# Phase projections in slots 14 to 21 and their tanh in the gelu session of a pipelined decoder kernel

## The chip, the core and the metric

The kernel runs on one core of a Trainium2 chip. The core has a matrix engine (TensorE, PE), a vector engine (VectorE, DVE), an activation engine (ScalarE, ACT), a general engine (GpSimd, POOL) and a queue engine that only starts DMA transfers here (SyncE, SP). Each runs its own instruction stream in order; semaphores tie the streams together. The metric is the device time of one launch in microseconds.

## The reference

A decoder block over 8 batches of 512 tokens, width 256, 16 heads of 16, in fp32, with a LayerNorm behind each of three parts:

```python
q_phi = pi * tanh(x @ Wq_phi.T); k_phi = pi * tanh(x @ Wk_phi.T)      # part 1: self attention
q_amp = rms(softplus(x @ Wq_amp.T)); k_amp = rms(softplus(x @ Wk_amp.T))
scores = (q_amp*cos(q_phi)) . (k_amp*cos(k_phi)) + (q_amp*sin(q_phi)) . (k_amp*sin(k_phi))
x = layernorm(x + softmax(causal(scores / 4 * exp(scale))) @ v @ Wo.T)
# part 2: cross attention on ctx, difference of two softmaxes, rms over each head
x = layernorm(x + rms((softmax(s1) - lam * softmax(s2)) @ v2) @ W_o)
# part 3: the 384 of 512 tokens with the highest router score go through gelu(x @ w_block)
x = layernorm(x + where(selected, gelu(x @ w_block), x))
```

The change concerns the phases of part 1: `x @ Wq_phi.T`, `x @ Wk_phi.T`, and the tanh of both. Sine and cosine of them are made from the sines of the whole and of the half angle.

## The kernel before

The kernel is a software pipeline over the batches. It runs in turns, t = -2 to 8, and a turn has 64 slots. In turn t four batches are worked on at once: X = batch t has its 64 groups of cross-attention scores, one per slot; T = batch t - 1 its tail (output projection, second LayerNorm, routing, the FFN and its gelu, third LayerNorm); A = batch t + 1 its self attention (four runs of five groups, from slots 1, 6, 19 and 24 on), first LayerNorm and the projections for cross attention; P = batch t + 2 the projections of self attention: amplitudes, phases, values, and the sines. In turns -2 and -1 there is no X and no T, in turn 0 no T; from turn 7 on there is no P.

The order of the work is written out by hand. Tables at the file's head give the slot of each step, and each engine's `body` goes through the slots and, inside a slot, through its steps in a fixed order. No scheduler moves anything.

What the change and the prediction touch:

- *Phase projections.* PE multiplies a block of 128 tokens by `w_phi` (queries and keys side by side, 512 columns) into a bank of `psM`: four matmuls with half the block's features each (`phases` to `project_block` to `project`; all projections through it have line 1437). There are four blocks, at the slots of `PHI = {27: 0, 30: 1, 33: 2, 36: 3}`. DVE copies each to SBUF (`phase_arguments`, line 944, event `phi_sb`). The amplitudes are at slots 26, 29, 32 and 35, the values `v1` at 41 and 42.
- *psM.* The tile has two banks that all projections and transposes share in turns, in the order in which they stand in the program. PE may write a bank when the use two places earlier has been emptied (`claim`, table built by `Banks` from `slot_uses`); other engines empty them: DVE lines 944, 1018, 1020, 1030, 1048, 1109, ACT lines 760, 792, 800, 810.
- *The sines' session.* ACT has one activation table loaded at a time; `table(...)` (line 706) loads another. At slot 40 `phases` on ACT loads the table `sin_tanh`, takes the tanh of the phases in two halves of 1024 columns (line 772), the sine (776), the sine of the half angle (779), and loads `exp_ln` again. DVE makes the cosines of it (lines 950 and 952) behind the copy of v1 (958), and POOL rotates the amplitudes (600, 602).
- *The gelu session.* At slot 23 `gelu` on ACT loads `gelu_tanh`, takes gelu of the two halves of the FFN (line 792) and loads `exp_ln` again. It is run where the turn has a T.
- *The tail's steps in slots 14 to 25.* Slot 14: statistics of the second LayerNorm (DVE 907, POOL 639); slot 17: `route_scores` (DVE 1127); slot 18: transposes `x2T` on PE, emptied by DVE at line 1109; slot 20: score row; slot 22: FFN.

Exps of cross scores are ACT line 740, of self scores 732; cross scores PE line 1572, cross values 1589, self scores 1539, self values 1554, transposes 1448, Q2 and K2 projections 1506.

Of the kernel before, what the change touches and what calls it, by code (L numbers as in the profile page):

```python
# [3 lines left out]

# [44 lines left out]
SELF_START = (1, 6, 19, 24)  # L49
SELF_AT = {start + g: q * GROUPS1 + g for q, start in enumerate(SELF_START) for g in range(GROUPS1)}  # L50
SELF_VALUES = {start + d: (q, kbs) for q, start in enumerate(SELF_START) for d, kbs in ((3, (0,)), (5, (1, 3)), (6, (2,)))}
SELF_EVAC = {start + 7: q for q, start in enumerate(SELF_START)}
SELF_BACK = {start + 8: q for q, start in enumerate(SELF_START)}
CROSS_EVAC = {8 * q + 10: q for q in range(QUADS2 - 1)}
CROSS_BACK = {8 * q + 11: q for q in range(QUADS2 - 1)}


# [4 lines left out]
K2_LATE, Q2_LATE, V2_LATE = {6: 0, 16: 1}, {20: 0, 24: 1}, 9  # L62
SPLIT1_LATE, T1_LATE = each(7, 2), each(11, 2)
K2_EARLY, Q2_EARLY, V2_EARLY = {41: 0, 42: 1}, {45: 0, 51: 1}, 38
AMP, PHI, V1 = each(26, 3), {27: 0, 30: 1, 33: 2, 36: 3}, (41, 42)
RS_AT, TRIG_AT, ROTATE_AT = 40, 40, 41
SPLIT1_EARLY, T1_EARLY = each(47, 3), each(49, 3)
SCANS = (0, 2, 4, 5, 7, 8, 10, 12, 13, 16, 17, 19, 21, 23, 25, 26, 28, 29, 31, 33, 35, 36, 38, 39, 43, 45, 48, 52, 54, 57, 60, 62)
assert len(SCANS) == 2 * H
LAST_BACK, MEAN_AT, RMS_AT, ATT2_AT, WO2_AT = 3, 7, 8, 10, (12, 13)  # L70
NORM2_AT, ROUTE_AT, X2T_AT, SROW_AT, FFN_AT, GELU_AT = 14, 17, 18, 20, 22, 23
RANK_AT, SELECT_AT, OUT_AT = {21: (0,), 22: (1,), 23: (2,), 24: (3,)}, 24, {25: (0,), 27: (1,), 28: (2,), 30: (3,)}
STATS3_AT, NORM3_AT = 31, 33
ATT1_AT, WO1_AT, NORM1_AT, X1_AT, X1T_AT = 34, (36, 37), 39, 40, 42


def slot_uses(n):

    uses = []
    if n in T1_LATE:  # L80
        uses += [("A", ("qT1", 1, T1_LATE[n]), [("q1_stacked", TB + T1_LATE[n])]),
                 ("A", ("kT1", 1, T1_LATE[n]), [("k1_stacked", TB + T1_LATE[n])])]
    if n in T1_EARLY:
        uses += [("P", ("qT1", 0, T1_EARLY[n]), [("q1_stacked", T1_EARLY[n])]),
                 ("P", ("kT1", 0, T1_EARLY[n]), [("k1_stacked", T1_EARLY[n])])]
    if n == LAST_BACK:
        uses += [("T", ("o2T", QUADS2 - 1), [("o2_sb", QUADS2 - 1)])]
    if n in CROSS_BACK:
        uses += [("X", ("o2T", CROSS_BACK[n]), [("o2_sb", CROSS_BACK[n])])]
    if n in SELF_BACK:  # L90
        uses += [("A", ("o1T", SELF_BACK[n]), [("att1", SELF_BACK[n])])]
    if n == ATT2_AT:
        uses += [("T", ("attT2", c), [("attT2_sb", c)]) for c in range(DC)]
    if n == X2T_AT:
        uses += [("T", ("x2T", c), [("x2T_sb", c)]) for c in range(DC)]
    if n == SROW_AT:
        uses += [("T", ("srow", p), [("srow_sb", p)]) for p in range(2)]
    if n == ATT1_AT:
        uses += [("A", ("attT1", c), [("attT1_sb", c)]) for c in range(DC)]
    if n in WO2_AT:  # L100
        uses += [("T", ("wo2", WO2_AT.index(n)), [("y2", WO2_AT.index(n))])]
    if n == FFN_AT:
        uses += [("T", ("ffn", p), [("h_g", p)]) for p in range(2)]
    if n in K2_LATE:
# [24 lines left out]
def slot_jobs(n):  # L129

    jobs = []
    if n in K2_LATE:
        jobs += [("X", ("k2", 1, K2_LATE[n]))]
    if n in Q2_LATE:
        jobs += [("X", ("q2", 1, Q2_LATE[n]))]
    if n in SPLIT1_LATE:
        jobs += [("A", (name, 1, SPLIT1_LATE[n])) for name in ("qT1", "kT1")]
    if n in K2_EARLY:
        jobs += [("A", ("k2", 0, K2_EARLY[n]))]
    if n in Q2_EARLY:  # L140
# [84 lines left out]
class Banks:  # L225


    def __init__(self):
# [3 lines left out]
        for turn in MAIN:  # L232
            for n in range(SLOTS):
                for stage, use, events in slot_uses(n):
# [6 lines left out]
                for stage, use in slot_jobs(n):  # L241
# [26 lines left out]
def build(nc, t):  # L268
# [4 lines left out]
    with ExitStack() as ctx:  # L273
# [165 lines left out]
        def _(sp_):  # L439
# [72 lines left out]
            for turn in MAIN:  # L512
                T, X, A, P_ = turn.T, turn.X, turn.A, turn.P
                for n in range(SLOTS):
                    if X is not None and n - 2 in K2_LATE:
                        stack2(X, "k2", 1, K2_LATE[n - 2])
                    if X is not None and n - 2 in Q2_LATE:
                        stack2(X, "q2", 1, Q2_LATE[n - 2])
                    if A is not None and n - 2 in K2_EARLY:
                        stack2(A, "k2", 0, K2_EARLY[n - 2])  # L520
                    if A is not None and n - 2 in Q2_EARLY:
                        stack2(A, "q2", 0, Q2_EARLY[n - 2])
                    if X is not None and n in K2_LATE:
# [1281 lines left out]
```

## Time and profile before

| | us |
|---|---|
| median of three runs | 1459.86 (1456.0 to 1460.28) |
| the profiled execution's own time | 1457.09 |
| its span in the trace | 1455.5 |
| PE busy | 1186.8 (82%) |
| ACT busy | 898.8 (62%) |
| DVE busy | 892.4 (61%) |
| POOL busy | 458.0 (31%) |
| steady turn (turns 1 to 5), each | 166.0 |

Times in the rows below are microseconds. A timeline's row gives the start, the duration, the engine, the line, the operation, the tile written and those read, the shapes and the number of instructions that the row joins; in brackets stand the idle time of the engine ahead of it and what ended it. Turn -2 begins at 0, turn -1 at 59.7, turn 0 at 157.6, and turns 1 to 5 at 311.5, 477.5, 643.5, 809.5 and 975.5. Ends of matmuls are modelled.

### The profile page before, as it was taken

Reading aid. Unit: us, or ns where it says so; the run is one execution under the profiler, and the core shown is the slowest. Engines: PE = TensorE matmul, PEld = TensorE weight load, DVE = VectorE, ACT = ScalarE, POOL = GpSimd, SP = SyncE. Lnnn points to the kernel's source line nnn. Section 1 sums busy time; section 2 is a strip of 40 time slices with the busy share of each in tenths; the row PEclk is TensorE's granted clock in tenths of the full one; section 3 lists DMA queues with packets and bytes.
Section 4 is the critical chain, followed back from the end, with each engine's and each line's share of the span. In section 5 each row is a group of like instructions: output and inputs, shape, how many; then the busy total and the mean of one; then the engine's idle time right before and its main releaser. Section 6 shows DMA issues by size and latency. Waiting matters only on the chain.

```text
span 1455.5 us, 21402 instructions
## 1 busy us (share of the span) xinstructions
PE 1186.8 (82%) x7586; PEld 498.7 (34%) x7586; DVE 892.4 (61%) x2346; ACT 898.8 (62%) x1011; POOL 458.0 (31%) x531
## 2 busy tenths in 40 slices
PE   5577789888998888988998888888898888977652
PEld 2334233324343343424333343424333243323121
DVE  3646455667567766667566765657567766455444
ACT  4443576685767757685667756676656857554540
POOL 4525112512253223612244222612244223002103
PEclk9698799999999999999999999999999999989986
DMA  4003475565747664574837655484746666776610
GB/s 161 10 1 71 137 176 153 129 191 131 183 127 164 170 152 121 133 202 119 195 114 161 172 149 144 116 217 118 170 123 138 188 135 187 181 201 163 201 64 17
DMA packets 104687, 206.86 MB, mean 142 GB/s; under 512 B 10368, under 2 KB 66048, under 8 KB 104576
## 3 DMA queue, kind: packets, MB, share of 16 engines
q1 hardware_dynamic: 103424, 201.24, 53.9%
q0 software_dynamic: 1152, 4.19, 0.7%
q8 instruction: 63, 1.03, 0.3%
q14 instruction: 48, 0.39, 0.1%
HBM read 184.43 MB, written 20.97 MB: 141 GB/s over the span
## 4 chain that ended last, share of the span: by engine, by line
PE 52%; DVE 22%; ACT 8%; issue 7%; DMA 5%; POOL 4%; SPq 0%; DVEq 0%; ACTq 0%; POOLq 0%
PE psM L1437 17%; PE psO L1589 10%; PE psM L1448 7%; PE psM L1506 7%; PE psS L1572 5%; PE psO L1554 3%; ACT ex L740 3%; DMA mask_t<-mask_dram 3%; PE psS L1539 3%; DVE mask_t L900 3%; POOL y L639 2%; ACT ex L732 2%; DVE stag L999 2%; DVE stag L1018 1%; DVE stag L995 1%
## 5 line engine op out<-in xcount | busy, mean ns | idle before, releaser
L740 ACT ACTIVATE ex<-psS 128x1024 f32<-128x1024 f32 x512 | 507.5, 1025 | 297.9 <-PE psS L1572 296.3
L1589 PE MATMUL psO<-ex,vals 128*17 128x512 f32 x2048 | 280.0, 619 | 29.3 <-DVE oT L1030 15.2
L613 POOL TENSOR_SCALAR_AFFINE_SELECT ex<-ex 128x256 f32<-128x256 f32 (+1 forms) x224 | 110.7, 509 | 516.6 <-ACT ex L732 516.5
L900 DVE SCALAR_TENSOR_TENSOR mask_t<-mask_t 128x512 f32<-128x512 f32 x256 | 181.9, 713 | 88.1 <-DMA mask_t<-mask_dram 87.8
L1572 PE MATMUL psS<-q_st,k_st 64*128 64x512 f16 x1024 | 197.5, 397 | 39.1 <-ACT ex L740 35.2
L732 ACT ACTIVATE ex<-psS 128x1024 f32<-128x1024 f32 x160 | 162.8, 1022 | 6.8 <-PE psS L1539 6.5
L1572 PEld LDWEIGHTS psS<-q_st,k_st 64*128 64x128 f16 x1024 | 46.3, 93 | 293.1 <-ACT ex L740 146.8
L1018 DVE CAST stag<-psM 128x512 f16<-128x512 f32 x64 | 44.2, 690 | 150.6 <-PE psM L1506 150.6
L1448 PE MATMUL psM<-ident,stag 128*128 128x128 f16 x1024 | 80.3, 231 | 67.9 <-DVE stag L1003 33.3
L1539 PE MATMUL psS<-q_st,k_st 128*128 128x384 f16 (+3 forms) x512 | 100.8, 312 | 24.4 <-ACT ex L732 16.1
L810 ACT ACTIVATE k_st<-psM 128x1024 f16<-128x1024 f16 x64 | 66.0, 1031 | 80.4 <-PE psM L1448 79.6
L1448 PEld LDWEIGHTS psM<-ident,stag 128*128 128x128 f16 x1024 | 64.2, 104 | 90.2 <-issue 46.7
L1554 PE MATMUL psO<-ex,vals 128*17 128x512 f32 (+3 forms) x1024 | 87.2, 436 | 2.0 <-POOL ex L613 1.5
L1448 PE MATMUL psM<-ident,oT 128*128 128x128 f32 x384 | 65.1, 298 | 26.9 <-DVE xT L1109 15.7
L639 POOL TENSOR_SCALAR y<-y,mv,rstd 128x256 f32<-128x256 f32 x64 | 83.0, 1308 | 1.7
L1048 DVE COPY o<-psM 128x272 f32<-128x272 f32 x64 | 28.2, 441 | 86.9 <-PE psM L1448 86.9
L628 POOL TENSOR_SCALAR rstd<-mv 128x4 f32<-128x4 f32 x24 | 8.1, 338 | 221.3 <-DVE mv L911 221.3
L1506 PE MATMUL psM<-xT,w_q 128*128 128x512 f32 x128 | 68.1, 657 | 11.1 <-DVE xT L1109 5.2
L1448 PEld LDWEIGHTS psM<-ident,oT 128*128 128x128 f32 x384 | 42.8, 147 | 93.1 <-issue 77.8
L585 POOL TENSOR_TENSOR work<-work 128x512 f32<-128x512 f32 x32 | 40.6, 1270 | 103.6 <-ACT work L764 102.0
L1437 PE MATMUL psM<-w_amp,xT 128*128 128x512 f32 x128 | 63.4, 619 | 7.8 <-DMA w_amp<-WkaT_dram 7.2
L1589 PEld LDWEIGHTS psO<-ex,vals 128*17 128x17 f32 x2048 | 35.0, 96 | 100.0 <-issue 82.6
(136 smaller groups left out, 1801.9 us busy)
## 6 DMA issues: line engine op xcount, KB each, us to landing
mask_t<-mask_dram SPq DMA_DIRECT2D x256, 512.0 KB, 4.8
scratch<-stag SPq DMA_DIRECT2D x64, 256.0 KB, 2.3
k_st<-scratch SPq DMA_DIRECT2D x128, 128.0 KB, 6.4
q_st<-scratch SPq DMA_DIRECT2D x128, 128.0 KB, 4.0
xT<-xT_dram SPq DMA_DIRECT2D x8, 512.0 KB, 7.5
x_tok<-x_dram SPq DMA_DIRECT2D x8, 512.0 KB, 6.0
ctxT<-ctxT_dram SPq DMA_DIRECT2D x8, 512.0 KB, 5.2
out_dram<-y POOLq DMA_DIRECT2D x8, 512.0 KB, 6.0
```

What stands on the lines that cost most here:

```text
L613: nc.gpsimd.affine_select(out=view, in_=view, compare_op=ALU.is_ge, fill=0.0, base=0, pattern=[[0, view.shape[1]], [1, P]], channel_multip ...
L639: nc.gpsimd.tensor_scalar(y[:, a, :], y[:, a, :], mv[:, n - 1, a, 0:1], rstd[:, n - 1, a:a + 1], ALU.subtract, ALU.mult).then_inc(sem[even ...
L732: nc.scalar.activation(ex1(g), pair(b, 1, g)[:, :], ACT.Exp, scale=1.0).then_inc(sem["exps1"], 1)
L740: nc.scalar.activation(ex2(g), pair(b, 2, g)[:, :], ACT.Exp, scale=DH ** -0.5).then_inc(sem["exps2"], 1)
L900: v.scalar_tensor_tensor(low, low, 0.0, high, ALU.not_equal, ALU.logical_or, accum_out=mask_bad[:, n:n + 1]).then_inc(sem["mask_seen"], 1)
L1437: i = mm(out, lhsT[:, c, :], w[:, c, w0:w0 + width], start=(c == 0), stop=(c == DC - 1))
L1448: i = nc.tensor.transpose(out[:, n * P:(n + 1) * P], src, identity)
L1506: i = mm(bank(b, use)[:, :], w[:, c, block_cols], srcT[:, c, :], start=(c == 0), stop=(c == DC - 1))
L1539: i = mm(pair(b, 1, n)[:, col:col + w], k1_st[:, h, kb * P:(kb + 1) * P], q1_st[:, h, kb * P:S], start=True, stop=True, skip_group_check=True)
L1554: i = mm(psO[1][32 * r:32 * r + VW, kb * P:S], vals1[:, kb, 4 * q + r, :], ex1(q * GROUPS1 + group)[:, col:col + w], start=(kb == 0), stop ...
L1572: i = mm(pair(b, 2, n)[:, j * BANK:(j + 1) * BANK], k_st[rows, h, kb * P:(kb + 1) * P], q_st[rows, h, :], start=True, stop=True)
L1589: ins = mm(psO[0][32 * stream:32 * stream + VW, :], vals2[:, kb, 2 * q + hh, :], ex2(2 * i + hh)[:, j * BANK:(j + 1) * BANK], start=(kb == ...
```

## The change

The tables become fields of a class `Plan`, so that a turn could have tables of its own (`PLANS`, empty here); the numbers in them are the same but for `PHI`. The four phase projections go to slots 14, 16, 18 and 21. The tanh leaves `phases` on ACT and is done at the end of the gelu session, in which the table `gelu_tanh` is loaded; that session is now also run in turns that have a P and no T.

```diff
-AMP, PHI, V1 = each(26, 3), {27: 0, 30: 1, 33: 2, 36: 3}, (41, 42)
+    PHI: dict = field(default_factory=lambda: {14: 0, 16: 1, 18: 2, 21: 3})
...
+            def phase_tanh(b):
+                for i, h in enumerate(halves):
+                    wait(act, b, "phi_sb", 2 * i + 1)
+                    nc.scalar.activation(sn[:, h, :], sn[:, h, :], ACT.Tanh).then_inc(sem["tanh"], 1)
...
                 table("sin_tanh")
-                halves = [slice(0, 2), slice(2, TB)]
-                for i, h in enumerate(halves):
-                    wait(act, b, "phi_sb", 2 * i + 1)
-                    nc.scalar.activation(sn[:, h, :], sn[:, h, :], ACT.Tanh).then_inc(sem["tanh"], 1)
+                if b.exact:
+                    phase_tanh(b)
...
-            def gelu(b):
+            def gelu(b, phi=None):
                 table("gelu_tanh")
-                for p in range(2):
+                if b is not None:
+                    for p in range(2):
...
+                if phi is not None:
+                    phase_tanh(phi)
                 table("exp_ln")
...
-                    if T is not None and n == GELU_AT:
-                        gelu(T)
+                    if n == at.GELU_AT and (T is not None or P_ is not None):
+                        gelu(T, P_)
...
             def phases(b, a):
+                if a == 0:
+                    wait(pe, b, "xT_in")
```

(`b.exact` belongs to a second pass that runs only where a check of the softmax sums asks for it.)

PE in a steady turn, slots 18 and 19 (`ident,y` are the transposes of x2, `q_st,k_st` 128x512 the scores of a cross group). Before:

```order
L1448 MATMUL psM<-ident,y 128x128 [waits q1_stacked,x2]
L1448 MATMUL psM<-ident,y 128x128 x3
L1448 MATMUL psM<-ident,y 128x128 [waits k1_stacked]
L1448 MATMUL psM<-ident,y 128x128 x3
L1572 MATMUL psS<-q_st,k_st 128x512 [waits exps2]
L1572 MATMUL psS<-q_st,k_st 128x512
```

The same place after:

```order
L1500 MATMUL psM<-ident,y 128x128 [waits q1_stacked,x2]
L1500 MATMUL psM<-ident,y 128x128 x3
L1500 MATMUL psM<-ident,y 128x128 [waits k1_stacked]
L1500 MATMUL psM<-ident,y 128x128 x3
L1489 MATMUL psM<-w_phi,xT 128x512 [waits x2T_sb]
L1489 MATMUL psM<-w_phi,xT 128x512
L1626 MATMUL psS<-q_st,k_st 128x512 [waits exps2]
```

Phase block 2 (`w_phi`) stands between the x2 transposes and the scores of slot 19, and waits for the first of the two transposed halves to be copied out (`x2T_sb`).

ACT at the start of the program, in turn -2 (`misc_full`: a bank of psM is filled). Before:

```order
L706 ACT_TABLE_LOAD
L712 ACTIVATE head_scale<-head_scale 128x16 [waits amp_in]
L760 ACTIVATE work<-psM 128x512 [waits misc_full,pool_const]
L762 ACTIVATE work<-work 128x512 [waits abs_x]
L764 ACTIVATE work<-work 128x512 [waits exp_x]
```

After:

```order
L749 ACT_TABLE_LOAD
L755 ACTIVATE head_scale<-head_scale 128x16 [waits amp_in]
L749 ACT_TABLE_LOAD [waits pool_const]
L814 ACTIVATE work<-work 128x1024 [waits phi_sb] x2
L749 ACT_TABLE_LOAD
L803 ACTIVATE work<-psM 128x512 [waits misc_full]
L805 ACTIVATE work<-work 128x512 [waits abs_x]
```

The tanh (L814) with a table load on either side now stands ahead of the first logarithms. In turns -2, -1 and 0, which have no T, these are two loads each that were not there: 33 loads in all become 39.

ACT at the gelu session of a steady turn. Before:

```order
L740 ACTIVATE ex<-psS 128x1024 [waits pv2,scores2]
L732 ACTIVATE ex<-psS 128x1024 [waits pv1,scores1]
L706 ACT_TABLE_LOAD
L792 ACTIVATE work<-psM 128x512 [waits misc_full] x2
L706 ACT_TABLE_LOAD
L740 ACTIVATE ex<-psS 128x1024 [waits pv2,scores2]
L732 ACTIVATE ex<-psS 128x1024 [waits pv1,scores1]
```

After:

```order
L783 ACTIVATE ex<-psS 128x1024 [waits pv2,scores2]
L775 ACTIVATE ex<-psS 128x1024 [waits pv1,scores1]
L749 ACT_TABLE_LOAD
L842 ACTIVATE work<-psM 128x512 [waits misc_full] x2
L814 ACTIVATE work<-work 128x1024 [waits phi_sb] x2
L749 ACT_TABLE_LOAD
L783 ACTIVATE ex<-psS 128x1024 [waits pv2,scores2]
L775 ACTIVATE ex<-psS 128x1024 [waits pv1,scores1]
```

The tanh (L814) comes behind the two gelus and ahead of the load of `exp_ln`.

## Rows read from the trace of the kernel before

**Rows 1.** Chain that ended last: shares of the span by engine, by line.

```profile
PE 52%; DVE 22%; ACT 8%; issue 7%; DMA 5%; POOL 4%; SPq 0%; DVEq 0%; ACTq 0%; POOLq 0%
PE psM L1437 17%; PE psO L1589 10%; PE psM L1448 7%; PE psM L1506 7%; PE psS L1572 5%; PE psO L1554 3%; ACT ex L740 3%; DMA mask_t<-mask_dram 3%; PE psS L1539 3%; DVE mask_t L900 3%; POOL y L639 2%; ACT ex L732 2%; DVE stag L999 2%; DVE stag L1018 1%; DVE stag L995 1%
```

**Rows 2.** Turn 3: us; busy PE, PEld, DVE, ACT, POOL (count); clock, DMA, GB/s.

```profile
643.50:809.50 166.00, 143.81 (x948) 60.26 (x948) 109.92 (x289) 111.32 (x126) 57.02 (x64) 0.99 0.61 152
```

**Rows 3.** Groups by line, ACT: count, busy us, mean ns of one, idle before.

```profile
L706 ACT ACT_TABLE_LOAD x33 | 42.3, 1283 | 1.5 <-PEq L1798 0.9
...
L772 ACT ACTIVATE work<-work 128x1024 f32<-128x1024 f32 x16 | 16.0, 1048 | 0.1
```

**Rows 4.** PE timeline of turn 3, slots 15 to 22.

```profile
685.07 0.61 PE L1448 MATMUL psM<-ident,stag 128*128 128x128 f16 x8 [2.08 <-DVE att L1042]
...
693.87 1.09 PE L1448 MATMUL psM<-ident,y 128*128 128x128 f32 x8 [1.16 <-POOL y L639]
694.89 0.39 PE L1572 MATMUL psS<-q_st,k_st 64*128 64x512 f16 x2
...
704.85 3.72 PE L1437 MATMUL psM<-w_ffn,att_T 128*128 128x256 f32 x16
```

**Rows 5.** DVE timeline of turn 3, slot 18.

```profile
695.02 1.28 DVE L1109 COPY att_T<-psM 128x512 f32<-128x512 f32 x2
```

**Rows 6.** Timeline of all engines, turn 3, slots 22 to 25.

```profile
708.94 1.02 ACT L740 ACTIVATE ex<-psS 128x1024 f32<-128x1024 f32 x1 [3.82 <-PE psS L1572]
...
713.29 1.28 ACT L706 ACT_TABLE_LOAD   x1
...
714.59 1.02 ACT L740 ACTIVATE ex<-psS 128x1024 f32<-128x1024 f32 x1
...
715.66 0.39 PE L1572 MATMUL psS<-q_st,k_st 64*128 64x512 f16 x2 [0.84 <-ACT ex L740]
```

**Rows 7.** PE timeline of turn 3, slots 27 to 37.

```profile
725.07 1.98 PE L1437 MATMUL psM<-w_phi,xT 128*128 128x512 f32 x4
...
738.39 0.65 PE L1448 MATMUL psM<-ident,oT 128*128 128x128 f32 x4 [1.32 <-DVE oT L1025]
...
747.03 1.05 PE L1589 MATMUL psO<-ex,vals 128*17 128x512 f32 x8 [1.29 <-issue]
...
754.29 0.39 PE L1572 MATMUL psS<-q_st,k_st 64*128 64x512 f16 x2
```

**Rows 8.** Timeline of all engines, turn 3, slots 41 to 43.

```profile
768.24 1.99 ACT L779 ACTIVATE work<-work 128x1024 f32<-128x1024 f32 x2
...
770.51 0.69 DVE L958 COPY vals<-psM 128x512 f32<-128x512 f32 x1 [0.24 <-PE psM L1437]
...
776.61 1.09 PE L1448 MATMUL psM<-ident,oT 128*128 128x128 f32 x4 [2.62 <-DVE xT L1109]
...
778.59 1.52 PE L1589 MATMUL psO<-ex,vals 128*17 128x512 f32 x8
```

**Rows 9.** Timeline of all engines at the program's start (turn -2).

```profile
3.89 0.47 SPq L444 DMA_DIRECT2D w_v<-WvT_dram  x1
...
7.23 3.78 PE L1437 MATMUL psM<-w_amp,xT 128*128 128x512 f32 x4 [7.23 <-DMA w_amp<-WkaT_dram]
...
24.80 1.27 POOL L585 TENSOR_TENSOR work<-work 128x512 f32<-128x512 f32 x1 [1.46 <-ACT work L764]
...
27.94 0.31 ACT L722 ACTIVATE rs<-ss 128x128 f32<-128x128 f32 x1 [3.22 <-DVE ss L963]
...
34.77 1.22 DVE L950 TENSOR_TENSOR work<-work 128x1024 f32<-128x1024 f32 x1 [3.41 <-ACT work L779]
```

**Rows 10.** DMA issues of the start: KB each, us from issue to landing.

```profile
w_v<-WvT_dram SPq DMA_DIRECT2D x1, 256.0 KB, 5.5
```

**Rows 11.** ACT timeline of turn -1, slots 20 to 24.

```profile
86.70 4.01 ACT L732 ACTIVATE ex<-psS 128x1024 f32<-128x1024 f32 x4 [0.21 <-PE psS L1539]
```

**Rows 12.** PE timeline of turn 4, slot 15.

```profile
851.67 1.01 PE L1448 MATMUL psM<-ident,stag 128*128 128x128 f16 x8 [2.08 <-DVE att L1042]
```

More of the change, by code:

```diff
@@ L3 @@
 import itertools
+from dataclasses import dataclass, field
 import numpy as np
@@ L69 @@
[L69 to L77, printed above, removed]
[L79 to L92 removed]
+@dataclass
@@ L233, in __init__ @@
             for n in range(SLOTS):
-                for stage, use, events in slot_uses(n):
+                for stage, use, events in slot_uses(turn.at, n):
                     b = turn.stage(stage)
@@ L240, in __init__ @@
                         last[k % 2] = [(b, *e) for e in events]
-                for stage, use in slot_jobs(n):
+                for stage, use in slot_jobs(turn.at, n):
                     b = turn.stage(stage)
@@ L252, in __init__ @@
                     groups += [(turn.X, "exps2", n)]
-                if turn.A is not None and n in SELF_AT:
-                    self.group[turn.A.n, 1, SELF_AT[n]] = len(groups), (groups[-2] if len(groups) >= 2 else None)
-                    groups += [(turn.A, "exps1", SELF_AT[n])]
+                if turn.A is not None and n in turn.at.SELF_AT:
+                    self.group[turn.A.n, 1, turn.at.SELF_AT[n]] = len(groups), (groups[-2] if len(groups) >= 2 else None)
+                    groups += [(turn.A, "exps1", turn.at.SELF_AT[n])]
         self.total = len(self.use)
@@ new lines, in body @@
+                    if X is not None and n in at.Q2_LATE:
+                        split2(X, "q2", 1, at.Q2_LATE[n])
+                    if A is not None and n in at.K2_EARLY:
+                        split2(A, "k2", 0, at.K2_EARLY[n])
+                    if A is not None and n in at.Q2_EARLY:
+                        split2(A, "q2", 0, at.Q2_EARLY[n])
+                    if P_ is not None and n in at.AMP:
+                        amplitudes(P_, at.AMP[n])
+                    if P_ is not None and n in at.PHI:
+                        phase_arguments(P_, at.PHI[n])
@@ L1667, in body @@
[L1667 to L1675 removed]
+                        out_project(A, "wo1", at.WO1_AT.index(n), att_T, w_o1)
@@ new lines, in body @@
+                    if A is not None and n in at.K2_EARLY:
+                        project2(A, "k2", 0, at.K2_EARLY[n])
+                    if A is not None and n in at.Q2_EARLY:
+                        project2(A, "q2", 0, at.Q2_EARLY[n])
+                    if A is not None and n == at.V2_EARLY:
+                        cross_attention_values(A, 0)
+                    if P_ is not None and n in at.AMP:
+                        amplitudes(P_, at.AMP[n])
+                    if P_ is not None and n in at.PHI:
+                        phases(P_, at.PHI[n])
@@ L1676, in body @@
+                    if P_ is not None and n in at.V1:
+                        self_attention_values(P_, at.V1.index(n))
+                    if A is not None and n == at.X1T_AT:
                         wait(pe, A, "x1", TB - 1)
```

452 lines of the change are left out of this document (244 added, 208 removed).

## The prediction

> **What bounds the kernel now.** I read the chain that ended last first [rows 1]. TensorE (PE) holds 52% of it, VectorE (DVE) 22%, ScalarE (ACT) 8%, and its costliest line, L1437 with 17%, is the one that all the phase projections run through. So a steady turn is a queue of PE work with short gaps in it, and what counts is which gap a moved step falls into. The busy time by turn comes next [rows 2]: a steady turn (turns 1 to 5, of which turn 3 is shown) takes 166.0 us, of which PE is busy 143.81, so about 22 us per turn are PE waits. ACT has 111.32 and DVE 109.92: each has slack on average, and each ends PE's waits at certain slots. Then I walked turn 3 slot by slot in the timelines, in the part where phases are put in, the part where they leave and the part of the sines [rows 3 to 8]. The other four steady turns have the same waits in slots 14 to 25. Turns -2, -1 and 0, which fill the pipeline, were walked apart [rows 9 to 11]; turns 6 to 8 have no stage P and stay as they are.
>
> **The change part by part.** The sum is made against the profiled execution's 1457.1 us, 2.8 under the median of 1459.86. One phase projection is four matmuls in about 1.9 us of PE [rows 7] and one DVE copy. The order of POOL and SP is unchanged. I write +x for "later than before", at the same point of the program.
>
> *Phases 0 and 1, slots 14 and 16.* 3.8 us of PE are put in. Ahead of the slot-15 transposes PE waited 2.08 us for DVE, and ahead of the x2 transposes of slot 18 1.16 us for POOL [rows 4]; these two alone are 3.24 us. Phase 0 nearly disappears in the first: slot 15's values are at +0.45. The K2 projection is at +0.6, slot 17's values, behind phase 1, at +1.65, and the last wait brings slot 18's transposes to +0.65. DVE's statistics (L907, right behind L1042) are late by a phase copy, 0.65, and these lead to POOL's x2, so this wait can't close further. 3.8 us cost 0.65.
>
> *Phase 2, slot 18.* It now stands directly behind the x2 transposes, and takes the bank of psM that the first of them filled. DVE empties that bank with L1109, which comes at 695.02 behind the route scores and L1030 [rows 5], and now behind the phase-1 copy and a later mask scan: by adding them I get the bank free at about 697.5, 1.95 after PE is there. With its own 1.9 us the group of slot 19 goes from 694.89 to 699.4, +4.5 (0.65 + 1.95 + 1.9). This wait isn't in the trace. Its lower bound is 0, if L1109 ran as soon as the transposes had ended; its upper is the 2.6 us of the largest DVE wait on PE in this turn [rows 8]. The hand walk lies between, and nearer the upper row, since the copy has the same queue ahead of it.
>
> *Phase 3, slot 21.* PE has no wait there, ACT waited 3.82 us for PE [rows 6]: fully on the path. With part of the score-read waits gone, the ffn matmuls go from 704.85 [rows 4] to 711.1, +6.25.
>
> *The tanh in the gelu session.* Two instructions of 1048 ns [rows 3], 1.95 us start to start, between the gelus and the second table load [rows 6]. In turns 1 to 6 the session existed, so no load is added. The exp behind it goes from 714.59 to 722.8. The cross group of slot 25, which already waited 0.84 us for ACT there [rows 6], goes from 715.66 to 723.85, **+8.2**: the tanh adds its full 1.95, and PE stands idle for about 2.85 us.
>
> *Slots 26 to 37, from which the phases are gone.* 7.6 us of PE leave, and four copies of DVE. The group of slot 29 is at +6.0, but the transposes of slot 32 were waiting 1.32 us for DVE, and the values of slot 35 1.29 [rows 7]; their releasers have come earlier too, so PE gains there only part: +4.45, +2.55 (slot 34), +2.0 (slot 35), and +0.25 at slot 37's group (754.29 to 754.5 [rows 7]). The gain is 7.95 us.
>
> *The sines' session, slots 40 to 43.* ACT is done 1.95 earlier, but it isn't last there. The half sines ended at 770.23, the v1 copy L958 began at 770.51 behind PE's v1, and the cosines stand behind it on DVE [rows 8]. Then PE waits 2.62 for the L1109 behind the cosines. So the shorter session is worth nothing at the end. A steady turn is thus at **+0.25** by the walk.
>
> *The clock.* After the 2.62 us wait PE runs at half its speed for some us: eight values matmuls took 1.52 us there and four transposes 1.09 [rows 8], where they take 1.05 and 0.65 elsewhere [rows 7]; with the score matmuls between them turn 3 loses 1.2. After the 2.08 wait of slot 15 the same was seen in one of five turns: turn 4's eight transposes took 1.01 [rows 12], turn 3's 0.61 [rows 4]. The new wait of 2.85 us at slot 25 has the length of the first. Bounds: 0 and 2.4 a turn (double turn 3's loss, as the wait may come twice, behind phase 2 too); I take 1.2, as behind the nearest row in length. Steady turns: 5 x (0.25 + 1.2) = **+7.25**.
>
> *Turn -2.* The phases come ahead of the amplitudes. PE started at 7.23 with w_amp [rows 9]; now it needs the phase and v weights, the latter issued at 3.89 [rows 9] and 5.5 us under way [rows 10], about 9.4. Four phases end at 18.6, copy and second tanh at 20.3, a table load of 1.28 [rows 3], logs from 21.6, POOL's squares at about 2.35 a block (1.27 [rows 9] and a shorter one): the last sum moves from 27.9 [rows 9] to 34.2. The sines then lack 2.0 of tanh ahead of them: the first cosine moves from 34.77 [rows 9] to 39.1, **+4.3**.
>
> *Turn -1.* No T, so a gelu session is opened for the tanh alone: 2 x 1.28 + 2.0 = 4.56 on ACT. The phases cost 2.4 up to slot 19 and 1.9 at slot 21: the exp of slot 24, the fourth of the row at 86.70 [rows 11], is at +9.0. Only 3.7 come back by slot 40: **+5.3**. *Turn 0* has no T either, and no x2 transposes for phase 2 to wait behind: the slot-25 group is at +6.8, and the 7.9 of a steady turn come back: **-1.1**.
>
> Sum: 4.3 + 5.3 - 1.1 + 7.25 = 15.75; 1457.1 + 15.75 = **1473 us**.
>
> By the row, a load began at 713.29, took 1.28 and the exp behind it began at 714.59 [rows 6]: a switch costs its load and no more. The Trainium skill, in "ScalarE: Activation LUTs", section "What ACT_TABLE_LOAD costs", counts about 1380 ns of drain beside a load's 1283 ns, so that a switch of sets is about 2.66 us. The trace has no room for that drain; by the page the six added loads would cost an estimated 8 us more than the sum has, and 1481 would come out.
>
> **The rivals.** (1) *More is lost*: phase 2's bank wait at 2.6 and a half-speed stretch behind it too, 2 to 4 us a turn more, 1480 to 1490. For it: both sit behind DVE waits like the ones seen. Against it: four of five turns ran on at full speed after slot 15's wait. (2) *No difference*: phase 2 finds its bank free (1.95 x 5 = 9.8 less) and the clock falls in few turns, 1458 to 1463. For it: L1109 started with no wait for PE at 695.02, so DVE's order there is tight, and a little less ahead of it frees the bank. Against it: the phase-1 copy is what is added ahead. (3) *Faster*, the other side: the phase copies that leave slots 27 to 36 are what made L1025 and the evacuation ahead of slot 35 late. Then the waits of 1.32 and 1.29 [rows 7] disappear: 2.6 a turn, 13 in five turns: without the clock's 6, 1473 - 19 = 1454, and about 1450 with phase 2's wait halved. It decides from about 2 us a turn on. Against it: the amplitude copies and the mask scans stay, and PE comes 4 to 6 us later to these very points, so both sides of the wait move. (4) *The loads cost more*: as if each of the six took twice its 1.28 [rows 3], 7.7 us, 1481. Against it: ACT went on 0.02 us after a load [rows 6]. That the change doesn't do what it says is excluded by the order: the phases stand in slots 14 to 21, the tanh between the gelus and the load.
>
> **How the numbers follow.** Forecast, 1465 to 1478: 0.5. More lost: 0.14, and the loads: 0.04. No difference: 0.18. Faster: 0.14. Leaving out the faster case and the upper part of the first rival, 1457 to 1486 holds 8 in 10. Changes under 0.3% (4.4 us about the median) can't be told from none: slower 0.68, same 0.18, faster 0.14.
>
> **What would show it.** Slot 18's x2 transposes within 1 us of their place in the turn; the phase behind them with a DVE wait of about 2 us (L1109 named); the slot-25 group 8 us later in the turn, with a wait of 2 to 3 us for ACT, and half-speed matmuls behind it; the gap closing to under 1 us by slot 37; the wait for L1109 in slot 43 still there; five turns of 167 to 168 us; turns -2 and -1 about 4 and 5 longer. I am wrong if a steady turn is under 165.5, for which the waits of slots 32 and 35 would have to be gone, or if slot 37 is still several us late, which would mean that the loss in slots 18 to 25 is not won back.

## The result and the profile after

The changed kernel takes 1516.84 us (median of 4 runs, 1515.57 to 1517.63), the kernel before 1457.93 beside it: a ratio of 1.0411, 95% interval 1.0383 to 1.0439. It is 59 us slower; 1473 was forecast, with a range that ended at 1486. The sign was right, the size was not.

In the changed kernel projections are L1489, transposes L1500, cross scores L1626, cross values L1643, self scores L1593, the Q2 projection L1560, exps L783 and L775, table loads L749. Its chain that ended last hardly differs from [rows 1]: PE has 52% as before, ACT 11% for 8%. The window of turn 3 tells more. Columns as in [rows 2]:

```profile
676.40:850.50 174.10, 151.06 (x950) 62.50 (x948) 110.41 (x290) 111.58 (x127) 56.70 (x64) 0.94 0.57 145
781.00:786.00 5.00, 4.90 (x18) 2.01 (x18) 3.89 (x16) 1.18 (x3) 0.34 (x1) 0.66 0.46 150
791.30:797.50 6.20, 6.20 (x22) 3.27 (x18) 1.74 (x4) 2.05 (x4) 5.54 (x6) 0.72 0.00 0
```

The first row answers [rows 2]. The turn is 174.1 us where it was 166.0. PE is *busy* 151.06 us where it was 143.81, with the same number of matmuls to within two: 7.25 of the 8.1 us are busy time. Its waits are 174.10 - 151.06 = 23.04 us, and were 22.19: +0.85. (The two windows don't begin at quite the same point of the program. From the self scores of slot 1 to those of the next turn, 643.57 to 810.17 before and 679.02 to 853.34 now, the turn grew from 166.60 to 174.32, by 7.47 of busy time and 0.25 of waits.) The granted clock fell from 0.99 to 0.94. The two short stretches, at slots 32 and 35, show where: 0.66 and 0.72, a mixture of the two rates (1.2 and 2.4 GHz). The same stretches of the kernel before, not shown so far, ran at the full rate:

```profile
738.40:743.90 5.50, 5.50 (x22) 1.96 (x22) 4.06 (x15) 2.77 (x4) 1.10 (x1) 1.00 0.29 98
748.50:754.30 5.80, 5.80 (x22) 2.89 (x20) 2.43 (x5) 2.77 (x4) 5.48 (x5) 1.00 0.14 37
```

Now PE through turn 3 of the changed kernel; the columns are start, duration, engine, line, operation, tiles, shapes, count, and in brackets the wait and what ended it:

```profile
716.93 0.66 PE L1500 MATMUL psM<-ident,oT 128*128 128x128 f32 x4
...
729.62 1.09 PE L1500 MATMUL psM<-ident,y 128*128 128x128 f32 x8
732.67 3.00 PE L1489 MATMUL psM<-w_phi,xT 128*128 128x512 f32 x4 [1.95 <-DVE att_T L1161]
...
760.50 0.39 PE L1626 MATMUL psS<-q_st,k_st 64*128 64x512 f16 x2 [2.73 <-ACT ex L783]
...
762.37 1.91 PE L1643 MATMUL psO<-ex,vals 128*17 128x512 f32 x8
...
781.10 0.98 PE L1500 MATMUL psM<-ident,oT 128*128 128x128 f32 x4 [0.98 <-DVE oT L1077]
781.88 3.28 PE L1489 MATMUL psM<-w_amp,xT 128*128 128x512 f32 x4
...
790.31 1.05 PE L1643 MATMUL psO<-ex,vals 128*17 128x512 f32 x8 [1.83 <-issue]
...
792.02 3.33 PE L1489 MATMUL psM<-w_amp,xT 128*128 128x512 f32 x4
...
797.53 0.39 PE L1626 MATMUL psS<-q_st,k_st 64*128 64x512 f16 x2
...
819.85 1.09 PE L1500 MATMUL psM<-ident,oT 128*128 128x128 f32 x4 [3.39 <-DVE xT L1161]
...
821.84 1.91 PE L1643 MATMUL psO<-ex,vals 128*17 128x512 f32 x8
823.67 2.95 PE L1560 MATMUL psM<-xT,w_q 128*128 128x512 f32 x4
```

Read it in pairs: a wait, and the work behind it. Behind the 1.95 us in slot 18, four matmuls of a phase take 3.00 us where four take 1.98 in [rows 7]. Behind 2.73 us in slot 25, eight values matmuls take 1.91 (1.05 in [rows 7]). Behind the wait of 0.98 in slot 32, w_amp takes 3.28, and behind 1.83 in slot 35 3.33. Behind the 3.39 of slot 43 the values take 1.91, where [rows 8] has 1.52, and the Q2 projection 2.95, where it took 1.98 before. Against [rows 4, 6, 7], and counted from the transposes of o at the start of slot 14 (681.46 before, 716.93 here, 35.47 apart), PE is 0.28 us late at slot 18, 9.37 at slot 25, and still 7.77 at slot 37 (754.29 and 797.53). The 1.4 us of slot 43 don't reach the turn's end: a wait of the kernel before, shown here, is gone at the same place of the changed one (844.87).

```profile
801.70 1.07 PE L1448 MATMUL psM<-ident,stag 128*128 128x128 f16 x16 [1.36 <-DVE stag L1003]
```

Over the whole run the first sine of a turn is a good mark. Turns 0 and 5, before and after:

```profile
268.81 1.99 ACT L776 ACTIVATE work<-work 128x1024 f32<-128x1024 f32 x2
...
1099.82 1.99 ACT L776 ACTIVATE work<-work 128x1024 f32<-128x1024 f32 x2
```

```profile
285.58 2.00 ACT L824 ACTIVATE work<-work 128x1024 f32<-128x1024 f32 x2
...
1155.86 2.00 ACT L824 ACTIVATE work<-work 128x1024 f32<-128x1024 f32 x2
```

16.8 us are lost by turn 0, 39.3 in the five turns from there on, and 2.9 more up to the end of the spans (1455.5 and 1514.4), where nothing was forecast. The same five turns as windows, first before, then after:

```profile
268.81:1099.82 831.01, 725.07 (x4741) 303.17 (x4740) 552.26 (x1455) 559.19 (x631) 283.78 (x321) 0.98 0.60 152
```

```profile
285.58:1155.86 870.28, 755.36 (x4741) 312.38 (x4740) 557.66 (x1455) 559.17 (x630) 284.45 (x321) 0.94 0.57 146
```

The matmuls are the same 4741. Their busy time grew by 30.3 us, 6.1 a turn, and PE's waits by 9.0, 1.8 a turn. So turn 3, with hardly any more waiting, isn't quite typical: about three quarters of the loss in these turns are rate, the rest is waiting. Ahead of turn 0's first sine it is the other way round: PE's busy time up to there is 202.82 us where it was 203.45 (with 8 matmuls fewer), so the 16.8 us are nearly all waits.

The start of the program, beside [rows 9]:

```profile
27.56 1.26 POOL L628 TENSOR_TENSOR work<-work 128x512 f32<-128x512 f32 x1 [1.46 <-DVE work L992]
...
31.41 1.26 POOL L628 TENSOR_TENSOR work<-work 128x512 f32<-128x512 f32 x1 [1.46 <-ACT work L807]
...
38.39 0.31 ACT L765 ACTIVATE rs<-ss 128x128 f32<-128x128 f32 x1 [6.98 <-DVE ss L1015]
...
43.33 1.61 DVE L1002 TENSOR_TENSOR work<-work 128x1024 f32<-128x1024 f32 x1 [1.52 <-ACT work L827]
```

### The profile page after: what moved, and what is told of

Its sections match the earlier page's. It is cut to its first block, busy times and chain, and to the rows that moved or that the text cites. A ratio compares the mean times of both kernels' runs of the same rounds, so it can differ in the third digit from the quotient of the medians.

```text
span 1514.4 us, 21415 instructions
## 1 busy us (share of the span) xinstructions
PE 1221.0 (81%) x7586; PEld 508.8 (34%) x7586; DVE 901.1 (60%) x2346; ACT 906.4 (60%) x1017; POOL 460.7 (30%) x531
## 4 chain that ended last, share of the span: by engine, by line
PE 52%; DVE 22%; ACT 11%; issue 7%; DMA 4%; POOL 3%; SPq 1%; DVEq 0%; ACTq 0%; POOLq 0%
PE psM L1489 18%; PE psO L1643 10%; PE psM L1500 7%; PE psM L1560 6%; PE psS L1626 5%; ACT ex L783 4%; PE psS L1593 3%; PE psO L1608 3%; DVE mask_t L952 3%; ACT ex L775 2%; DMA mask_t<-mask_dram 2%; ACT L749 2%; POOL y L682 1%; DVE stag L1051 1%; DVE o L1132 1%
## 5 line engine op out<-in xcount | busy, mean ns | idle before, releaser
L783 ACT ACTIVATE ex<-psS 128x1024 f32<-128x1024 f32 x512 | 506.5, 1025 | 337.8 <-PE psS L1626 336.2
L1643 PE MATMUL psO<-ex,vals 128*17 128x512 f32 x2048 | 285.1, 630 | 29.6 <-issue 13.6
L1626 PE MATMUL psS<-q_st,k_st 64*128 64x512 f16 x1024 | 198.9, 400 | 54.1 <-ACT ex L783 48.9
L775 ACT ACTIVATE ex<-psS 128x1024 f32<-128x1024 f32 x160 | 162.5, 1021 | 8.1 <-PE psS L1593 8.0
L1626 PEld LDWEIGHTS psS<-q_st,k_st 64*128 64x128 f16 x1024 | 46.6, 93 | 313.9 <-issue 162.6
L1593 PE MATMUL psS<-q_st,k_st 128*128 128x384 f16 (+3 forms) x512 | 103.6, 319 | 25.8 <-ACT ex L775 19.6
L1500 PE MATMUL psM<-ident,stag 128*128 128x128 f16 x1024 | 78.2, 228 | 54.5 <-DVE stag L1055 33.6
L1500 PE MATMUL psM<-ident,oT 128*128 128x128 f32 x384 | 68.9, 311 | 29.9 <-DVE xT L1161 20.4
L1500 PEld LDWEIGHTS psM<-ident,stag 128*128 128x128 f16 x1024 | 62.6, 102 | 77.4 <-DVE stag L1055 38.7
L1489 PE MATMUL psM<-w_phi,xT 128*128 128x512 f32 x128 | 69.4, 674 | 19.3 <-DVE att_T L1161 9.8
L1489 PE MATMUL psM<-w_amp,xT 128*128 128x512 f32 x128 | 77.4, 739 | 3.7 <-DVE work L992 3.5
L1560 PE MATMUL psM<-xT,w_q 128*128 128x512 f32 x128 | 71.0, 682 | 11.1 <-DVE xT L1161 5.2
L1500 PEld LDWEIGHTS psM<-ident,oT 128*128 128x128 f32 x384 | 45.0, 152 | 96.6 <-issue 83.5
```

The source lines that it names most:

```text
L775: nc.scalar.activation(ex1(g), pair(b, 1, g)[:, :], ACT.Exp, scale=1.0).then_inc(sem["exps1"], 1)
L783: nc.scalar.activation(ex2(g), pair(b, 2, g)[:, :], ACT.Exp, scale=DH ** -0.5).then_inc(sem["exps2"], 1)
L1489: i = mm(out, lhsT[:, c, :], w[:, c, w0:w0 + width], start=(c == 0), stop=(c == DC - 1))
L1500: i = nc.tensor.transpose(out[:, n * P:(n + 1) * P], src, identity)
L1560: i = mm(bank(b, use)[:, :], w[:, c, block_cols], srcT[:, c, :], start=(c == 0), stop=(c == DC - 1))
L1593: i = mm(pair(b, 1, n)[:, col:col + w], k1_st[:, h, kb * P:(kb + 1) * P], q1_st[:, h, kb * P:S], start=True, stop=True, skip_group_check=True)
```

## Experiments

Theory C (the clock) says that the steady turns lose their 8 us since PE, after a wait or two waits close together, runs at the lower of its two rates for some us, and that the change makes such waits: two new ones (slots 18 and 25), and the two old ones in slots 32 and 35, which the phases used to keep apart. Where a loss or a gain is split below, "rate" is the change of PE's busy time for the same matmuls, and the rest is waits. Rival T puts the loss down to the tanh's session alone, rival W to the sum of PE's work and waits, with the clock a side effect. Times are medians; ratios are to the kernel before, run on the same chip.

**The tanh back with the sines.**

```diff
-STEADY = Plan()
+STEADY = Plan(PHI={14: 0, 16: 1, 18: 2, 21: 3}, TANH_LATE=True)
...
-                if b.exact:
+                if b.exact or tanh:
                     phase_tanh(b)
...
-                    if n == at.GELU_AT and (T is not None or P_ is not None):
-                        gelu(T, P_)
+                    if n == at.GELU_AT and (T is not None or (P_ is not None and not at.TANH_LATE)):
+                        gelu(T, None if at.TANH_LATE else P_)
```

> The changed kernel with the tanh taken back into the sines' session; the phase projections stay in slots 14, 16, 18 and 21, and no table load is added. Theory C (the clock): a steady turn is 8 us longer mainly because PE runs at half rate behind four places where it now waits (slots 18, 25, 32 and 35), so this edit takes away one of them: the wait of 2.73 us at slot 25 goes back to under 1 and the half-rate stretch behind it goes, some 3.3 us a turn, 17 in five turns, and about 8 in the first three turns, which lose their extra session. About 1490. The waits and half-rate matmuls at slots 18, 32 and 35 stay. Rival T (the tanh's session is nearly the whole loss): about 1460. Rival P (only the places of the phases matter): about 1510.

1486.02 us, ratio 1.0194 (1.0172 to 1.0215). So the session is worth 31 of the 59 us, near what C gave and far from T's 1460. Its five steady turns take 850.04 us for 870.28; of these 20.2 us 9.3 are rate and 10.9 waits. The fill gives 3.3, where C had put 8. This run also holds a comparison that no edit could have made cleaner. Turns 3 and 4, slots 31 to 35, on PE:

```profile
764.91 0.39 PE L1627 MATMUL psS<-q_st,k_st 64*128 64x512 f16 x2 [0.83 <-ACT ex L784]
766.29 1.11 PE L1501 MATMUL psM<-ident,oT 128*128 128x128 f32 x4 [0.98 <-DVE oT L1078]
767.19 3.10 PE L1490 MATMUL psM<-w_amp,xT 128*128 128x512 f32 x4
...
775.43 1.05 PE L1644 MATMUL psO<-ex,vals 128*17 128x512 f32 x8 [1.82 <-issue]
...
777.32 3.15 PE L1490 MATMUL psM<-w_amp,xT 128*128 128x512 f32 x4
...
935.60 0.39 PE L1627 MATMUL psS<-q_st,k_st 64*128 64x512 f16 x2 [0.83 <-ACT ex L784]
936.97 0.66 PE L1501 MATMUL psM<-ident,oT 128*128 128x128 f32 x4 [0.98 <-DVE oT L1078]
937.47 1.88 PE L1490 MATMUL psM<-w_amp,xT 128*128 128x512 f32 x4
...
945.01 1.05 PE L1644 MATMUL psO<-ex,vals 128*17 128x512 f32 x8 [2.34 <-issue]
...
946.48 1.88 PE L1490 MATMUL psM<-w_amp,xT 128*128 128x512 f32 x4
```

The program is the same in both turns and PE waits for the same things: 0.83, 0.98 and 1.82 us in turn 3, 0.83, 0.98 and 2.34 in turn 4. In turn 3 the transposes behind them take 1.11 us and the two w_amp 3.10 and 3.15; in turn 4 0.66, 1.88 and 1.88. Measured over whole turns:

```profile
718.02:888.70 170.68, 149.97 (x950) 62.59 (x949) 111.30 (x292) 111.61 (x126) 56.74 (x64) 0.95 0.58 149
888.70:1055.63 166.93, 145.77 (x950) 60.70 (x949) 112.77 (x292) 111.61 (x126) 58.08 (x64) 0.98 0.59 152
```

3.75 us between two turns that differ in PE's rate: busy time by 4.20, with 0.45 more of waiting on the other side. These waits don't always bring the rate down; when they do, it costs this much. The four other steady turns of the run took 170.7 to 172.2, like turn 3.

The two turns also price what left the stretch. From the self values (L1609) ahead of slot 29's w_amp to slot 36's first `w_o` it takes 21.8 us in turn 3 (758.93 to 780.72) and 19.0 in turn 4 (929.62 to 948.62). In the kernel before, with two phases inside, it took 21.0 (729.68 to 750.64). So taking out 3.8 us of PE work gives back 2.0 at full rate, and costs 0.8 at half.

**Each phase computed twice.**

```diff
+    AGAIN: dict = field(default_factory=lambda: {27: 0, 30: 1, 33: 2, 36: 3})
...
+                    if P_ is not None and n in at.AGAIN:
+                        project_block(P_, ("again", at.AGAIN[n]), xT, at.AGAIN[n], w_phi, 2 * D)
```

> The changed kernel with each phase projection computed a second time on PE at its old slot (27, 30, 33, 36), into a bank of psM that nobody reads: 7.6 us more of PE work a turn, no work on any other engine. Theory C: the work fills the waits of slots 31 to 35 and keeps the clock up, so the w_amp projections of slots 32 and 35 go back from 3.3 to 1.9 us, and the time is about that of the changed kernel, 1510 to 1525. Rival W (PE's work is what counts, the clock is a side effect): eight times 7.6 us of PE on the path, about 1560 to 1577.

1527.69 us, ratio 1.0489: 10.9 more than the changed kernel, 2.7 over C's range, and 32 or more under W's. Some 60 us of PE work (128 more matmuls of about 0.47 us, start to start) cost 11. A part of what happened is in the mean duration of the amplitude projections, of the changed kernel and of this one (mean ns behind the comma):

```profile
L1489 PE MATMUL psM<-w_amp,xT 128*128 128x512 f32 x128 | 77.4, 739 | 3.7 <-DVE work L992 3.5
```

```profile
L1492 PE MATMUL psM<-w_amp,xT 128*128 128x512 f32 x128 | 62.9, 614 | 2.2 <-DVE work L995 1.8 <-ACT att_T L855 0.3
```

The useless work fills gaps, and the useful work beside it goes back from 739 to 614 ns. In the five steady turns (874.47 us) the 80 added matmuls would be 37.6 us; PE's busy time grew by 17.1 (772.45) and its waits fell by 12.9. So some 20 us came back by the rate and 13 by filled waits, and W's number was high also because it let nothing fall into a wait.

**The tanh's work alone, in the kernel before.**

```diff
-            def gelu(b):
+            def gelu(b, phi=None):
...
+                if phi is not None:
+                    act.wait_ge(phi_in, 16 * N_PHI)
+                    wait(act, phi.back(1), "lo1", 4 * TB - 1)
+                    for p in range(2):
+                        nc.scalar.activation(tt[:, 2 * p:2 * p + 2, :], w_phi[:], ACT.Tanh)
```

> The kernel before with two tanh of 1024 columns added to the gelu session of turns 1 to 5, on numbers that nothing uses (the phases and their own tanh stay where they were). Theory C: the wait at slot 25 grows from 0.84 to about 2.8 us, PE runs at half rate behind it for some us, and as the phases still fill slots 27 to 36 nothing else falls: 2 to 3 us a turn, about 1468 to 1473. Rival A (the next slots absorb it): 1458 to 1462. Rival T (the tanh's session is the whole loss): 1490 or more.

1477.79 us, ratio 1.0151 (1.0115 to 1.0187): 20 us slower, more than C gave, and well off both rivals. Slot 25 of turn 3 on PE (cross scores are L1577 here, values L1594):

```profile
728.80 0.39 PE L1577 MATMUL psS<-q_st,k_st 64*128 64x512 f16 x2 [2.72 <-ACT ex L740]
...
730.45 1.91 PE L1594 MATMUL psO<-ex,vals 128*17 128x512 f32 x8
```

The wait is 2.72 us, as in the changed kernel, and the values behind it run at half rate. A steady turn is about 169.1 us, 3.1 more than before: 1.9 of wait and the rest of rate. Slots 32 and 35 keep their waits of 1.33 and 1.30 and their full rate, since the phases still stand there. So a delay at slot 25 isn't absorbed further down, which my walk had taken for granted. Five times 3.1 is 15.5; some 3.6 us of this run lie ahead of turn 1's slot 18, where the added work doesn't run yet. Up to turn 0's first sine the program is that of the kernel before, and of the 2.0 us lost there (270.77 for 268.81) 1.7 are rate: 205.19 us of busy time for the 203.45 of the same 1208 matmuls. Why the rate was lower in this execution is open.

**Two phases early, two late.**

```diff
+STEADY = Plan(PHI={14: 0, 16: 1, 30: 2, 33: 3}, TANH_LATE=True)
```

> Phases 0 and 1 in slots 14 and 16, phases 2 and 3 in slots 30 and 33, the tanh in the sines' session. Theory C: the two early ones fall into waits that PE has anyway and cost 0.6 us a turn, the two late ones keep the waits of slots 31 to 35 apart, and 3.8 us of PE leave slots 27 to 37: a steady turn of 163 to 166 us, 1440 to 1458. Rival J (what leaves slots 27 and 36 joins the waits there, and PE's clock falls): 1462 to 1475.

1446.34 us, ratio 0.9926 (0.9906 to 0.9945): faster than the kernel before. The places on PE that answer to [rows 4] and [rows 7]:

```profile
686.02 1.20 PE L1501 MATMUL psM<-ident,stag 128*128 128x128 f16 x16 [0.71 <-DVE att L1095]
...
695.11 1.09 PE L1501 MATMUL psM<-ident,y 128*128 128x128 f32 x8
...
738.21 0.66 PE L1501 MATMUL psM<-ident,oT 128*128 128x128 f32 x4 [1.33 <-DVE oT L1078]
738.70 1.88 PE L1490 MATMUL psM<-w_amp,xT 128*128 128x512 f32 x4
...
746.86 1.05 PE L1644 MATMUL psO<-ex,vals 128*17 128x512 f32 x8 [1.30 <-issue]
```

The early phases fill PE's waits: 0.71 is left of 2.08, and the 1.16 for POOL is gone. The late ones keep slots 32 and 35 as they were, waits of 1.33 and 1.30 and w_amp at 1.88. A steady turn is 162 to 163.7 us.

**Two early, with turn -2 as before.**

```diff
+PLANS = {t: Plan(PHI={27: 0, 30: 1, 33: 2, 36: 3}, TANH_LATE=True) for t in (-2,)}
```

> As the run with two phases early (slots 14, 16, 30 and 33, tanh with the sines), but turn -2, which only fills the pipeline, keeps the old slots 27, 30, 33 and 36. With two phases early the first sine of turn -2 was 7.0 us later than in the kernel before, since the phases then wait for weights that land last. If that loss is one of the fill and nothing hides it, 1446.3 - 7 = 1439 to 1441; if a later turn hides it, 1444 to 1447.

1439.87 us, ratio 0.9889 (0.9859 to 0.9919): 6.5 us less by the medians, and 5.4 by the ratios, as the two runs were on different chips. So most of the 7.0 of the fill comes back, and no later turn hides it. This is the fastest version of the study.

**Useless work in two waits.**

```diff
+    AGAIN: dict = field(default_factory=lambda: {24: 0, 31: 1})
```

> The changed kernel with two projections a turn that nobody reads, on PE alone: one at the end of slot 24, ahead of the wait of 2.73 us for ACT, and one at the end of slot 31, ahead of the waits of 0.8 and 1.0. 3.8 us more of PE work a turn. Theory C: the waits are filled, and the matmuls behind them run at full rate, so the useless work makes the kernel faster: 1500 to 1512 against 1516.8. Rival W (work adds up): 1530 to 1547. Rival N (the work is hidden and the clock costs nothing): 1515 to 1520.

1507.64 us (1497.64 to 1511.19), ratio 1.0339 (1.0293 to 1.0385). Two projections more a turn, which nobody reads, and the kernel is 9 us *faster* than the changed one; of the three readings only C allows for that. (The intervals of the two ratios just touch, 1.0385 and 1.0383; the runs, 1497.64 to 1511.19 and 1515.57 to 1517.63, don't overlap.) Slots 25, 32 and 35 of turn 3 on PE (cross scores L1629, self scores L1596, projections L1492, values L1646):

```profile
757.79 0.39 PE L1629 MATMUL psS<-q_st,k_st 64*128 64x512 f16 x2 [1.02 <-ACT ex L786]
758.70 0.61 PE L1596 MATMUL psS<-q_st,k_st 128*128 128x512 f16 x2 [0.52 <-ACT ex L778]
...
777.57 1.88 PE L1492 MATMUL psM<-w_amp,xT 128*128 128x512 f32 x4
...
785.29 1.58 PE L1646 MATMUL psO<-ex,vals 128*17 128x512 f32 x8 [2.52 <-ACT ex L786]
...
787.71 2.57 PE L1492 MATMUL psM<-w_amp,xT 128*128 128x512 f32 x4
```

The 2.73 us in slot 25 are 1.02, and the self scores behind them take 0.61 again; w_amp of slot 32 takes 1.88. In slot 35, where no filler stands, the wait has grown to 2.52, and the rate falls for a part of the work. In the five steady turns (856.65 us, 13.6 less) the 40 added matmuls, 18.8 us of work, lengthen PE's busy time by 1.3 only (756.61), and its waits fall by 14.9; the fill is 5.2 longer. One thing isn't taken apart: a filler also takes a place in the order of psM's two banks, and some of the waits may have moved for that reason.

**The old order in the fill.**

```diff
+PLANS = {t: Plan(PHI={27: 0, 30: 1, 33: 2, 36: 3}, TANH_LATE=True) for t in (-2, -1, 0)}
```

> The changed kernel with turns -2, -1 and 0 as before (phases in slots 27 to 36, tanh with the sines), all others as changed. Up to the sines of turn 0 the changed kernel is 16.8 us behind the one before. If that is lost in the fill and nothing gives it back: 1516.8 - 16.8 = 1500. If the longer turns behind it hide a part: 1505 to 1515.

1498.33 us, ratio 1.0293: 18.5 less than the changed kernel. What is lost in the fill is given back nowhere. The five steady turns take 868.63 us, against 870.28, so their loss doesn't hang on the fill.

**Phase 2 in slot 19.**

```diff
-    PHI: dict = field(default_factory=lambda: {14: 0, 16: 1, 18: 2, 21: 3})
+    PHI: dict = field(default_factory=lambda: {14: 0, 16: 1, 19: 2, 21: 3})
```

> The changed kernel with phase 2 in slot 19 instead of 18: it no longer stands right behind the x2 transposes, whose bank it waited for (1.95 us) and behind which its own matmuls took 3.0 us instead of 1.9. If wait and half rate go: some 3 us a turn, 1500 to 1504. If the bank's wait only moves to the next user of psM, 1512 to 1518.

1498.89 us, ratio 1.029 (1.0273 to 1.0308): 18 less, by one slot. The phase in turn 3 and its neighbours:

```profile
728.04 1.05 PE L1643 MATMUL psO<-ex,vals 128*17 128x512 f32 x8 [0.59 <-ACT ex L783]
...
729.52 1.88 PE L1489 MATMUL psM<-w_phi,xT 128*128 128x512 f32 x4
```

It waits for no bank and takes 1.88 us where it took 3.00 behind 1.95; a wait of 0.59 for an exp has come in its place. The steady turn is 170.7 us, 3.3 less, about half of it rate. Slots 32 and 35 stay at half rate in this run (w_amp 3.11 and 3.17 in turn 3).

**Only the late places changed.** Against the fastest version, phases 2 and 3 stand in slots 27 and 36 instead of 30 and 33:

```diff
-STEADY = Plan(PHI={14: 0, 16: 1, 30: 2, 33: 3}, TANH_LATE=True)
+STEADY = Plan(PHI={14: 0, 16: 1, 27: 2, 36: 3}, TANH_LATE=True)
```

> As the run with two early phases and the first turn as before (1439.9), but the two late phases in slots 27 and 36 instead of 30 and 33: the same work of every engine, only its place against the waits of slots 31 to 35 differs. Theory C: between slots 28 and 35 the waits stand closer together again, PE's rate falls behind them as in the changed kernel, the w_amp projections of slots 32 and 35 take about 3.2 us instead of 1.9, and a steady turn is 2 to 4 us longer: 1452 to 1462. Rival W (only the sum of PE's work and waits counts): 1438 to 1444.

1459.89 us, ratio 1.0004 (0.9987 to 1.0021): all of the gain is gone by the place of two projections, 20 us by the medians and about 17 by the ratios, as the two versions ran on different chips. Turn 3, slots 32 to 35:

```profile
742.12 1.88 PE L1490 MATMUL psM<-w_amp,xT 128*128 128x512 f32 x4
...
749.84 1.05 PE L1644 MATMUL psO<-ex,vals 128*17 128x512 f32 x8 [2.52 <-ACT ex L784]
...
751.58 3.30 PE L1490 MATMUL psM<-w_amp,xT 128*128 128x512 f32 x4
```

The first w_amp kept its rate in this turn, the second, behind 2.52 us, took 3.30. Over the run the mean w_amp matmul is 724 ns, against 619 in the fastest version, 75.9 us busy against 63.4. But PE's busy time as a whole grew by 8.0 only (1193.9 for 1185.9), and its waits by 12.2, among them the 2.52 in slot 35 where the version with 30 and 33 has 1.30. The stretch from slot 29's self values to slot 36's `w_o` takes 20.9 us here (734.28 to 755.13) and 21.0 in the fastest version (720.52 to 741.50), which has two phases inside it: the phases left it, and waits and the half rate of slot 35 took what they left. So W's number is refuted, but C explains the lesser part: work in the right place also fills waits that stand there anyway.

## Why the prediction was wrong

**The clock.** This is the step that failed: "I take 1.2, as behind the nearest row in length", bounded by 2.4 a turn. PE's busy time grew by 6.1 a turn over the five, and by 7.5 in turn 3. Two things were missed in it. The forecast had the rate fall once more a turn, behind slot 25; it falls behind slot 18 too, which I had only as a rival, in slots 32 and 35, which I hadn't at all, and for longer in slot 43. By the starts in turn 3 this is 1.6 us in slot 18, 1.3 in slot 25, 1.7 in each of 32 and 35, and 1.4 in slot 43. And I had judged a wait by its own length: slots 32 and 35 had waited 1.32 and 1.29 at full rate [rows 7], but with a phase between this wait and the one ahead of it. Without it two waits follow each other with one score group (0.39 us) between them. That this closeness is what brings the rate down is argued: in turn 4 of the run with the tanh back with the sines the same waits left PE at full rate. What decides it stays open; that the rate fell, and what it cost, is measured.

The Trainium skill, in "TensorE: Matmul & The Clock Gate", section "HAM oscillation — how this bites in real kernels", tells of bursts of matmuls that are short against the waits between them, so that each burst starts cold, at half rate. The trace agrees in kind (3.28 us for 1.88 behind slot 32's waits, 3.33 behind slot 35's), but not in each case, as that turn 4 shows (1.88 behind the same 0.83 and 0.98 us). The run with useless work in two waits fits the rule turned round.

**Slots 26 to 37, a gain of 7.95.** Measured 1.6 (9.37 late at slot 25, 7.77 at slot 37). A slot 37 "still several us late" is one of the prediction's own signs of being wrong. The work did go: 7.6 us. But the half rate took back 1.3 in slot 25's matmuls, 2.85 in the two w_amp and some 0.6 in the transposes of o, 4.7 in all, and the waits in this stretch are 0.58, 0.83, 0.98, 0.27 and 1.83, together 4.49, where they were 3.19. These two make 6.0 of the 6.35 that are missing. The waits of slots 32 and 35 don't stand still while PE arrives later: DVE copies what PE has just computed, so a delay of PE moves them along, as the run with the tanh's work alone showed.

**What held, and what held by luck.** Slots 14 to 18: +0.65 forecast, +0.28 measured. The wait behind the x2 transposes: 1.95 and 1.95, DVE L1161 (L1109 before) named. The wait in slot 25: 2.85 and 2.73. The sines' session: its waits are 3.39 where 0.71 + 2.62 stood, worth nothing as forecast; the longer half rate behind them is met by the wait of 1.36 that vanished near the turn's end. The turn without the clock: +0.25 forecast, and +0.25 of waits measured in turn 3, but by luck: 1.3 more in slots 26 to 37 and 1.36 less at the turn's end, neither of them forecast. Over the five turns the waits grew by 9.0, for 1.25 forecast. So the walk was good in the single waits that it named, up to slot 25, and a walk of waits is not a time where the rate depends on them.

**The fill.** Forecast 4.3 + 5.3 - 1.1 = 8.5, measured 16.8. In turn -2 the first cosine came 8.6 us late, 43.33 for 34.77 [rows 9], not 4.3. I had the squares on POOL follow each other by 2.35 us; they start 3.85 apart (27.56, 31.41), since DVE's maximum of a block (L992) stands in order behind its sum of the block before (L1015), which waits for POOL. The kernel before has the same spacing (20.95, 24.80), and the 1.46 us of idle time in its row [rows 9] shows it. That gives L765 at 38.39, for the 34.2 of the working. Turn -1 lost 6.9 (5.3 forecast), turn 0 another 1.3 (-1.1 forecast). As PE's busy time hardly changed in the fill, its loss is waits and not the clock; which waits, in turns -1 and 0, was not taken apart by a run.

**The rivals.** "More is lost" had the half rate behind phase 2, and stopped at 1490. "Faster" was right in one point only, seen in the run with two early phases: there is time to be had by phases in slots 14 and 16, where PE waits anyway. The added table loads cost their 1.28 us each: in turn -2 one begins at 20.35 and the logarithm's first step behind it at 21.65. The drain that the Trainium skill counts in "ScalarE: Activation LUTs", section "What ACT_TABLE_LOAD costs", isn't seen behind it, so its 8 us are no part of the loss.

The 39.3 us of the five steady turns, against 7.25 forecast, are 32 of the 43 us by which the sum was short: 24 of them by the rate (30.3, for 6 forecast), 8 by waits (9.0, for 1.25). The fill is 8.3, and the 2.9 behind turn 5's sine the rest.

## What to carry to other kernels

When work is moved out of a stretch in which an engine with a variable rate has waits, ask what stood between the waits: two short ones that come together can cost as much as the work that left saves. Put movable matmuls into waits, not only out of queues, and compare the busy time of the same matmuls before and after, not only the idle time. When a version gets slower, adding useless work in a gap is a cheap test of whether rate or work is the matter, if PE's busy time and its waits are then compared apart: both move.

## What the runs showed of the hardware

Two projections a turn that nobody reads made the kernel 9 us faster (1507.64 against 1516.84). The length of a wait alone doesn't tell what comes behind it: 1.95 us in slot 18 of the changed kernel had half rate behind it (3.00 us for 1.98), 2.08 in slot 15 of turn 3 before did not [rows 4]. And the same waits don't always have the same effect: in one run, of two turns with 0.83 and 0.98 us of waiting in the same places, one went on at full rate (w_amp 1.88 us) and the other at half (3.10), 3.75 us apart in the turn's length.
